# Routed experts in 16 blocks of 256 rows and 7 of 128, with the weights' splits spread over five half blocks

**Trace summary.** One profiled execution on the slowest core, in us unless ns is written; L12 is line 12 of the kernel. 1 busy time (PEld: TensorE's weight loads), 2 busy tenths in 40 slices (PEclk: granted clock), 3 DMA queues, 4 the chain that ended last, 5 costly groups with the idle time before them and its releaser, 6 DMA issues.

```text
span 2853.7 us, 33852 instructions
## 1 busy us (share of the span) xinstructions
PE 2544.4 (89%) x12002; PEld 1511.9 (53%) x12066; DVE 1866.7 (65%) x2241; ACT 1273.4 (45%) x2025; POOL 1383.1 (48%) x740
## 2 busy tenths in 40 slices
PE   5999849989988999998768788989988998999998
PEld 2454524444677999865223333333333333687776
DVE  4667875554655666556479888888978898722223
ACT  3443205531123655533456765665665444244333
POOL 0222238860040000061099999999999997122221
PEclk9999859999899999999989999999999899999999
DMA  6443683432063766561165676577567664200000
GB/s 219 137 144 100 84 110 87 94 104 89 12 233 132 248 239 237 183 193 54 64 172 162 169 190 188 169 192 217 173 185 193 172 209 160 100 1 15 15 1 30
DMA packets 281705, 390.52 MB, mean 137 GB/s; under 512 B 127152, under 2 KB 148656, under 8 KB 274128
## 3 DMA queue, kind: packets, MB, share of 16 engines
q1 hardware_dynamic: 271680, 341.28, 40.6%
q0 software_dynamic: 9296, 38.80, 5.5%
q10 hardware_dynamic: 576, 8.39, 0.7%
HBM read 314.74 MB, written 63.18 MB: 132 GB/s over the span
## 4 chain that ended last, share of the span: by engine, by line
PE 56%; DVE 15%; POOL 11%; issue 6%; SPq 4%; ACT 3%; DMA 3%; another core or an unknown queue 0%; PEldq 0%; DVEq 0%; ACTq 0%; POOLq 0%; PEld 0%
PE psum L1985 7%; POOL arena L772 5%; POOL arena L778 4%; PE psum L2163 4%; PE psum L2164 4%; PE psum L1932 4%; SPq L2239 3%; DVE psum L1523 2%; PE psum L2965 2%; PE psum L2778 2%; DVE arena L1523 2%; PE psum L1828 2%; PE psum L1830 2%; PE psum L1829 2%; PE psum L2136 2%
## 5 line engine op out<-in xcount | busy, mean ns | idle before, releaser
L772 POOL TENSOR_TENSOR arena<-arena 128x1024 f32<-128x1024 f32 x256 | 627.6, 2462 | 133.4 <-DVE arena L1508 82.8
L1985 PE MATMUL psum<-arena,cst 128*128 128x512 f32 x1024 | 504.8, 632 | 119.6 <-POOL arena L778 88.0
L1073 ACT ACTIVATE psum<-arena,negA 128x512 f32<-128x512 f32 x512 | 333.3, 682 | 268.0 <-DVE arena L1523 229.2
L1985 PEld LDWEIGHTS psum<-arena,cst 128*128 128x128 f32 x1024 | 191.8, 199 | 419.6 <-issue 196.2
L1523 DVE TENSOR_TENSOR_SCAN arena<-psum,arena 128x512 f32<-128x512 f32 x256 | 310.4, 1212 | 94.4 <-ACT psum L1073 70.8
L1523 DVE TENSOR_TENSOR_SCAN psum<-psum,arena 128x512 f32<-128x512 f32 x256 | 298.0, 1209 | 38.4 <-POOL arena L772 37.3
L778 POOL TENSOR_TENSOR arena<-arena 128x1024 f32<-128x1024 f32 x128 | 309.3, 2416 | 11.0 <-DVE arena L1523 11.0
L826 POOL TENSOR_TENSOR arena<-arena 128x512 f32<-128x512 f32 x64 | 92.3, 1443 | 324.2 <-ACT arena L1198 299.2
L1932 PE MATMUL psum<-arena 128*128 128x512 f32 x512 | 230.5, 593 | 1.3 <-PE psum L1932 0.8
L743 POOL DMA_INDIRECT arena<-o_scr,r_ix x32 | 35.1, 1097 | 371.1 <-DMA o_scr<-arena 361.8
L2327 POOL TENSOR_TENSOR arena<-arena,cst 128x512 f32<-128x512 f32 x64 | 77.0, 1232 | 278.2 <-DVE arena L2631 186.1
(11 more groups left out here) (352 smaller groups left out, 5124.4 us busy)
## 6 DMA issues: line engine op xcount, KB each, us to landing
arena<-bc_scr SPq DMA_DIRECT2D x256, 512.0 KB, 5.1
arena<-w_exp SPq DMA_DIRECT2D x23, 1408.0 KB, 6.0
arena<-in_gu SPq DMA_DIRECT2D x48, 512.0 KB, 4.4
arena<-in_inw SPq DMA_DIRECT2D x32, 512.0 KB, 4.3
arena<-in_dn SPq DMA_DIRECT2D x31, 512.0 KB, 6.8
x_scr<-arena SPq DMA_DIRECT2D x23, 512.0 KB, 6.3
arena<-x_scr SPq DMA_DIRECT2D x23, 512.0 KB, 7.4
o_scr<-arena SPq DMA_DIRECT2D x23, 512.0 KB, 6.0
```

Of the source, the lines that this page charges most:

```text
L772: nc.gpsimd.tensor_tensor(dB[:, k % 4], du[:, j:j + 2], BC[:, k % RING, 0].unsqueeze(1).broadcast_to([P, 2, T]), ALU.mult).then_inc(s["db_ ...
L1073: nc.scalar.activation(psum[:, bank], dt[:, b % 2, j + t], ACT.Exp, scale=negA2[:, at:at + 1]).then_inc(s["da_ok"], 1)
L1985: ins = mm(psum[:, t], ident, dB[:, k % 4, t], start=False, stop=(n == NS - 1), skip_group_check=True)
```

**Old kernel.**

| what | value |
|---|---|
| time, median of 3 | 2844.39 us (2835.4 to 2853.12) |
| profiled execution: time, span | 2855.45 us, 2853.7 us |
| TensorE matmul busy | 2544.4 us, 89% of the span |
| VectorE busy | 1866.7 us, 65% |
| ScalarE busy | 1273.4 us, 45% |
| GpSimd busy | 1383.1 us, 48% |
| matmuls of gate and up in the loop (L1828 to L1830), 46 half blocks | first start 887.5 us, last 1200.0 us |
| granted TensorE clock, mean of the span | 0.95 of full speed |

**Task.**

```
logits = x @ gate_weight.T
scores = softmax(logits)
topk_w, topk_idx = top_k(scores, 2)                  # 2 of E = 8 experts per token
combine = zeros((T, E)).at[arange(T)[:, None], topk_idx].add(topk_w)
gu = einsum('th,efh->tef', x, gate_up_weights)       # F = 352
act = silu(gu[..., :F]) * gu[..., F:]
y = einsum('tef,te,ehf->th', act, combine, down_weights)
sgu = x @ shared_gate_up.T
y = y + (silu(sgu[:, :Fs]) * sgu[:, Fs:]) @ shared_down.T
x = layernorm(x + y)
```

**Patch.** Of the 23 blocks, two in every three keep 256 rows and the third has 128 (`HALVES`), so there are 39 half blocks in place of 46. The full blocks come first in the scratch tensors and the short ones behind them (`ROW0`). An expert gets as many full blocks as its rows fill beyond a half, and a short block for what is left; where full blocks are left over, they are used in place of short ones. Three blocks are five half blocks, and the twelve pieces of their weights' splits follow a table (`PIECE_AT`): 3, 2, 2, 3 and 2 of them in a half block. All but the last piece of a half block now stand ahead of the half block's own work on ScalarE and VectorE, and the last one stands ahead of the next tokens' split.

```diff
 SC = NC0 - EC
 BLK = 2 * P
-NBLK = (2 * NTOK - E) // BLK + E
-NH = 2 * NBLK
+NPAIR = 2 * NTOK // BLK
+NBLK = NPAIR + E - 1
+NH = 2 * NPAIR + E - 1
+HALVES = [1 + (k % 3 < 2) for k in range(NBLK)]
+H0 = [sum(HALVES[0:k]) for k in range(NBLK + 1)]
+BLOCK_OF = [k for k in range(NBLK) for _ in range(HALVES[k])]
+ROW0 = [BLK * (2 * (k // 3) + k % 3) if k % 3 < 2 else BLK * NPAIR + P * (k // 3) for k in range(NBLK)]
+assert sum(HALVES) == NH and sorted(ROW0)[NPAIR - 1] == BLK * (NPAIR - 1)
 WGU = 2 * KT * FE
...
                 u = k % 2
                 if k >= 2:
-                    wait(sp, "bx_mm", 2 * (k - 1))
-                sp.dma_start(xr[:, u], x_scr[BLK * k:BLK * k + BLK].rearrange("(r p) c -> p r c", p=P)).then_inc(s[f"xr_in{u}"], 16)
+                    wait(sp, "bx_mm", H0[k - 1])
+                r, at = HALVES[k], ROW0[k]
+                sp.dma_start(xr[:, u, 0:r], x_scr[at:at + P * r].rearrange("(r p) c -> p r c", p=P)).then_inc(s[f"xr_in{u}"], 16)
 
             def store(k):
-                wait(sp, "bo_ok", 2 * k + 2)
-                sp.dma_start(o_scr[BLK * k:BLK * k + BLK].rearrange("(r p) c -> p r c", p=P), ob[:, k % 2]).then_inc(s[f"oo_out{k % 2}"], 16)
+                wait(sp, "bo_ok", H0[k + 1])
+                r, at = HALVES[k], ROW0[k]
+                sp.dma_start(o_scr[at:at + P * r].rearrange("(r p) c -> p r c", p=P), ob[:, k % 2, 0:r]).then_inc(s[f"oo_out{k % 2}"], 16)
 
...
                     act.wait_ge(s["sc_out"], 16 * 2 * NT)
                 if k >= 2 and j in (0, 2):
-                    wait(act, ("bu_mm", None, "bd_mm")[j], 2 * (k - 1))
+                    wait(act, ("bu_mm", None, "bd_mm")[j], H0[k - 1])
                 p, c0, c1 = piece[j]
...
 
             def rows_out(h):
-                k = h // 2
+                k = BLOCK_OF[h]
                 wait(act, "bd_mm", h + 1)
-                if k >= 2 and h % 2 == 0:
+                if k >= 2 and h == H0[k]:
                     wait(act, f"oo_out{k % 2}", 16 * (k // 2))
-                cp(ob[:, k % 2, h % 2], psum[:, 2 + h % 2]).then_inc(s["bo_ok"], 1)
+                cp(ob[:, k % 2, h - H0[k]], psum[:, 2 + h % 2]).then_inc(s["bo_ok"], 1)
 
...
             tokens_hi(0)
             for h in range(NH):
-                nx = h // 2 + 1
+                if h:
+                    for k, j in pieces(h)[:-1]:
+                        hi(k, j)
                 silu_b(h)
                 if h:
                     act_hi(h - 1)
-                if nx < NBLK:
-                    hi(nx, 2 * (h % 2))
+                    for k, j in pieces(h)[-1:]:
+                        hi(k, j)
                 if h == NH - 1:
                     round_x(2)
                 if h + 1 < NH:
                     tokens_hi(h + 1)
-                if nx < NBLK:
-                    hi(nx, 2 * (h % 2) + 1)
+                if h == 0:
+                    for k, j in pieces(h):
+                        hi(k, j)
                 if h:
...
                                     iota8.unsqueeze(1).broadcast_to([P, E, E]), ALU.is_gt))
             ch.link(v.tensor_reduce(nb_of, up, AX_X, ALU.add))
-            ch.link(v.tensor_tensor_scan(cb_of, ones8, nb_of, 0.0, ALU.mult, ALU.add))
-            ch.link(v.tensor_tensor(st_of, cb_of, nb_of, ALU.subtract))
+            pairs, singles, one_at, lim = rt[:, 64:72], rt[:, 72:80], rt[:, 80:96], rt[:, 96:97]
+            bound = rt[:, 104:120]
+            ch.link(v.scalar_tensor_tensor(out=up, in0=c_of.unsqueeze(2).broadcast_to([P, E, E]), scalar=-0.5,
+                                           in1=iota8.unsqueeze(1).broadcast_to([P, E, E]), op0=ALU.add, op1=ALU.is_gt))
+            ch.link(v.tensor_reduce(pairs, up, AX_X, ALU.add))
+            ch.link(v.tensor_tensor(singles, nb_of, pairs, ALU.subtract))
+            ch.link(v.tensor_scalar(pairs, pairs, float(BLK), None, ALU.mult))
+            ch.link(v.tensor_tensor_scan(cb_of, ones8, pairs, 0.0, ALU.mult, ALU.add))
+            ch.link(v.tensor_tensor_scan(one_at[:, 0:E], ones8, singles, 0.0, ALU.mult, ALU.add))
+            ch.link(v.tensor_tensor(one_at[:, E:2 * E], one_at[:, 0:E], singles, ALU.subtract))
+            ch.link(v.tensor_scalar(lim, cb_of[:, E - 1:E], -1.0 / BLK, float(NPAIR), ALU.mult, ALU.add))
+            ch.link(v.tensor_tensor(bound, one_at, lim.broadcast_to([P, 2 * E]), ALU.min))
+            ch.link(v.tensor_scalar(bound, bound, 0.0, None, ALU.max))
+            ch.link(v.tensor_tensor(bound, bound, one_at, ALU.add))
+            ch.link(v.scalar_tensor_tensor(out=bound, in0=bound, scalar=float(P), in1=cb_of[:, E - 1:E].broadcast_to([P, 2 * E]),
+                                           op0=ALU.mult, op1=ALU.add))
+            ch.link(v.tensor_copy(st_of, bound[:, 0:E]))
+            ch.link(v.tensor_tensor(nb_of, bound[:, E:2 * E], cb_of, ALU.subtract))
+            ch.link(v.tensor_tensor(c_of, cb_of, pairs, ALU.subtract))
             ch.link(v.tensor_tensor(cum, cum, tot_e, ALU.subtract))
-            ch.link(v.scalar_tensor_tensor(out=cum, in0=st_of.unsqueeze(2).broadcast_to([P, E, NT]), scalar=float(BLK), in1=cum,
-                                           op0=ALU.mult, op1=ALU.add))
+            ch.link(v.tensor_tensor(cum, cum, c_of.unsqueeze(2).broadcast_to([P, E, NT]), ALU.add))
             ch.link(v.tensor_tensor(tot_t, in_tile, cum.rearrange("p e t -> p t e"), ALU.add))
+            past = rt[:, 128:256].rearrange("p (t e) -> p t e", t=NT)
+            ch.link(v.tensor_tensor(past, tot_t, cb_of.unsqueeze(1).broadcast_to([P, NT, E]), ALU.is_ge))
+            ch.link(v.tensor_tensor(past, past, nb_of.unsqueeze(1).broadcast_to([P, NT, E]), ALU.mult))
+            ch.link(v.tensor_tensor(tot_t, tot_t, past, ALU.add))
             own = rt.rearrange("p (i t e) -> p i t e", i=2, t=NT)
             ch.link(v.tensor_tensor(own, hot, tot_t.unsqueeze(1).broadcast_to([P, 2, NT, E]), ALU.mult))
             slotf = cum.rearrange(flat)[:, 0:2 * NT]
             ch.link(v.tensor_reduce(slotf.rearrange("p (i t) -> p i t", i=2), own, AX_X, ALU.add))
             v.tensor_copy(slot_i, slotf).then_inc(s["sl_ok"], 1)
-            past = rt[:, 0:NBLK * E].rearrange("p (j e) -> p j e", j=NBLK)
-            ch.link(v.tensor_tensor(past, jota.unsqueeze(2).broadcast_to([P, NBLK, E]),
-                                    cb_of.unsqueeze(1).broadcast_to([P, NBLK, E]), ALU.is_ge))
+            row0 = jota.rearrange("p m j -> p (m j)")[:, 0:NBLK].unsqueeze(2).broadcast_to([P, NBLK, E])
+            past, more = rt[:, 0:NBLK * E].rearrange("p (j e) -> p j e", j=NBLK), rt[:, NBLK * E:NBLK * (E + 1)]
+            ch.link(v.tensor_tensor(past, row0, cb_of.unsqueeze(1).broadcast_to([P, NBLK, E]), ALU.is_ge))
             ch.link(v.tensor_reduce(eidf, past, AX_X, ALU.add))
+            ch.link(v.scalar_tensor_tensor(out=eidf, in0=past[:, :, E - 1], scalar=-float(E), in1=eidf, op0=ALU.mult, op1=ALU.add))
+            ch.link(v.tensor_tensor(past, row0, st_of.unsqueeze(1).broadcast_to([P, NBLK, E]), ALU.is_ge))
+            ch.link(v.tensor_reduce(more, past, AX_X, ALU.add))
+            ch.link(v.tensor_tensor(eidf, eidf, more, ALU.add))
             ch.link(v.tensor_scalar(eidf, eidf, float(E - 1), None, ALU.min))
...
             add_shared(1)
             for h in range(NH):
-                nx = h // 2 + 1
                 if h:
+                    for k, j in pieces(h)[:-1]:
+                        lo(k, j)
                     act_lo(h - 1)
+                    for k, j in pieces(h)[-1:]:
+                        lo(k, j)
                 act_b(h)
                 if h + 1 < NH:
                     tokens_lo(h + 1)
-                if nx < NBLK:
-                    lo(nx, 2 * (h % 2))
-                    lo(nx, 2 * (h % 2) + 1)
+                if h == 0:
+                    for k, j in pieces(h):
+                        lo(k, j)
             rest_x(2)
...
             return (i // 2, i % 2) if 0 <= i < 2 * (B - 1) else (None, None)
 
+        PIECE_AT = (((0, 2), (0, 3), (1, 0)), ((1, 1), (1, 2)), ((1, 3), (2, 0)), ((2, 1), (2, 2), (2, 3)), ((3, 0), (3, 1)))
+
+        def pieces(h):
+
+            at = [(3 * (h // 5) + k, j) for k, j in PIECE_AT[h % 5]]
+            return [(k, j) for k, j in at if 0 < k < NBLK]
+
         piece = ((P, 0, WGU // 2), (P, WGU // 2, WGU), (P, WGU, WGU + 2 * D), (FT, WGU + 2 * D, WALL))
...
 
             def gate_or_up_b(h, w):
-                u = h // 2 % 2
+                u = BLOCK_OF[h] % 2
                 bank, free, done = ((G_BANK, "bs_ok", "bg_mm"), (U_BANK, "ba_ok", "bu_mm"))[w]
                 if w == 0:
                     wait(pe, "bxl_ok", h + 1)
-                    wait(pe, "wl_ok", 4 * (h // 2) + 2)
+                    wait(pe, "wl_ok", 4 * BLOCK_OF[h] + 2)
                 if h == 0:
```

More of the change, by code:

```diff
@@ L234, in build @@
         w_exp = scratch("w_exp", (E, P, WGU))
-        x_scr = scratch("x_scr", (NBLK * BLK, D))
-        o_scr = scratch("o_scr", (NBLK * BLK, D))
```

(34 more changed lines are left out.)

**Effect.** The kernel now needs 1.2% less time.

| what | before | after |
|---|---|---|
| median | 2840.08 us (4 runs, 2835.40 to 2853.12) | 2808.79 us (4 runs, 2803.15 to 2817.44) |
| ratio to before, 95% interval | 1 | 0.9878 (0.9849 to 0.9907) |
| profiled execution: time, span | 2855.45 us, 2853.7 us | 2808.16 us, 2806.4 us |

The changed kernel is faster by 1.2%, 31.3 us by the medians. It was timed twice more, on other occasions beside other kernels: ratios 0.9918 (0.9891 to 0.9945) and 0.9916 (0.9891 to 0.9941), 20.3 and 20.5 us less by the medians.

The account below looks back on a forecast made before the run. TensorE was taken to bound the loop over half blocks: 46.8 us saved by seven fewer, less 16 for stalls, 3 for the slots' chain and 1 for late loads, gives 27 us less, 2817 us, range 2798 to 2838.

Parts of the forecast that it names:

- Seven half blocks at 6.68 us each: Loop over half blocks: removing seven of 46, each 6.68 us of TensorE's time, saves 46.8 us.
- Stalls of 0.4 to 0.6 us in four of five half blocks: Loop: VectorE's last piece and gated product delay the tokens' rest, so TensorE's next gate stalls; 2.1 us per five, 16 us.
- A chain for the slots that costs 3 us: Computation of the slots: its longer chain of small operations costs perhaps 3 us.
- Late weights' loads, 1 us: Loop: a weights' load landing late, with about 11 us of room where there were about 15, costs perhaps 1 us.
- the strongest way to the other side: Loop: weights' loads, three in 33.4 us, land 2 us late each; 22 cost 44 us, stalls stay, time near 2860 us.

**Why the prediction was right.**

**The result.** 2817 us was forecast, 27 us less than before, with a range of 2798 to 2838; 2808.79 us was measured, 31.3 us less, and 2819.84 and 2818.86 us when the changed kernel was timed again, 20.3 and 20.5 us less. The main cause is the one named: the loop's time is TensorE's, 6.69 us per half block, and there are seven fewer. The loop fell from 325.2 to 288.1 us. That is 46.8 us for the seven half blocks, less 11.6 us of stalls that the new order brought, plus 2.0 us at its start, 37.2 in all against 37.1 measured.

**Seven half blocks at 6.68 us each.** Right. It could be read from the profile before the change since the chain of waits in the loop was TensorE without a gap. It isn't right for any order, though: with 39 half blocks and the old order of the weights' pieces the loop took 313.7 us and the kernel 0.9993 (0.9978 to 1.0007) of before. The prediction treated the new order only as a price. It is also what makes the count pay, since a block of 128 rows leaves less time to have the next block's first two pieces ready: with the old order the gate waited for one of them.

**Stalls of 0.4 to 0.6 us in four of five half blocks, 16 us in all.** The forecast put the last weights' piece and the gated product ahead of the next tokens' rest on VectorE, so that TensorE's next gate waits. The mechanism was right, the size 4 us too high: 0.39, 0.50, 0.39, 0.37 and 0 us, 1.67 per five where 2.1 were forecast, 11.6 us over the loop. With the tokens' rest put ahead of the gated product on VectorE, three of the four stalls vanished (steps of 6.70 us) and one grew to 0.86 us; with one piece moved as well all were gone and the loop took 277.1 us. The forecast had counted the wait of the gate alone; the fourth stall was down's, for the rest of the gated product, behind two large pieces at the head of the half block. The new order in the old kernel of 46 half blocks gave steps of 7.09 and 6.69 us in turn, with two pieces in each, so it is the place of the long last piece and not the number of pieces.

**A chain for the slots that costs 3 us.** Neither confirmed nor refuted, and probably too low. The chain of small operations is 5.0 us longer. 96 more such operations in the kernel before, 19.7 us, cost 22.7 us (0.80%, 0.55 to 1.05), so in proportion 5.0 us would cost 4 to 7.5, an estimate. 24 more, 4.9 us, cost 0.22% with an interval that holds zero (-0.02 to 0.45%), and the stretch ahead of the loop grew by only 0.5 us. With the 19.7 us the way is plain: VectorE's next split stands behind the chain, and TensorE waits for it. The Trainium skill says of this in "Perfetto Trace Analysis", Tensor Engine Instruction (MATMUL, LD_WEIGHTS), that VectorE's, ScalarE's and GpSimd's execution queues are strictly in order. The traces agree: a split whose weights had landed at 746.7 us began at 811.8, when the chain had ended, and TensorE waited 18.8 us for it.

**Late weights' loads, 1 us, and the strongest way to the other side.** The loads were not late. With three blocks loaded per 33.5 us and no stall at all ScalarE's copies waited 0.2 us for one. The one load that is waited for, the second block's at the start of the loop, was waited for before the change too (6.3 us then, 4.6 after). That way rested on a landing time that no row showed to be near its limit.

**What wasn't in the sum.** At the start of the loop the tokens of half block 1 now go ahead of the copy that waits for the second block's weights. That gave 2.0 us, and with the copy put back ahead of them the loop took 290.1 us in place of 288.1. TensorE waited there 7.1 us in one piece before, and 1.4, 0.5 and 3.3 us after; behind the wait the granted clock was 0.50 for 10 us before and for 6.6 us after, and in one profile of the changed kernel it did not fall there at all, and the loop was 3 us shorter. Against this gain stands the scan of layer 1, which the change does not touch: 1093.9 to 1097.6 us (1095.0 on average) in four profiles of kernels with the loop of before, 1093.8 to 1107.4 (1100.8) in the ten others. So some 6 us of the loop's gain may be lost there; whether they are, and why, is open, since the ranges overlap. One part of the scatter is how two engines meet, as the last section shows. Another may be the clock: TensorE was busy for 945.0 us of the scan at a mean granted clock of 0.97 in the run with one of the shortest scans, and for 957.5 us at 0.95 in the run with the longest.

**The sum.** With measured terms it is 46.8 - 11.6 + 2.0 = 37.2 us, less 5.7 us by estimate for the chain, 31.5 us, and 25.5 if the 6 us of the scan are the change's. The three measurements gave 20.3 to 31.3 us, so up to 11 us of the two smaller ones aren't accounted for. That 27 us lies in the midst of them is in part luck: stalls put 4 us too high, a load's 1 us that was not there and 2 us of the start left out set off a chain that was probably put too low and a scan that may be longer.

**What to carry to other kernels.**

When work items get smaller under a double-buffered preparation, count for each step when its first use comes, and not only the throughput: here 15% fewer half blocks left the kernel's time where it was (0.9993) with the preparation in its old place, and made it 0.8 to 1.2% shorter with it moved. On an in-order engine put first what the bottleneck waits for next: swapping two operations of 0.5 and 0.7 us on VectorE, and moving one piece, took 11 us off the loop (288.1 to 277.1) with no work removed. The loop shows this clearly; in the kernel's time the gain over the changed kernel is clear of noise only against two of its three measurements. A removed wait shows the next one: after the swap a wait of down's, which had been 3.2 us in total, was 7.4.

**What the runs showed of the hardware that was not expected.**

In the scan, one and the same operation on VectorE (128x2048, both inputs in SBUF) took 2.4 to 4.1 us as a rule and 6.2 to 6.4 us once or twice in five of the 14 profiles, beside GpSimd's multiplications. Timelines of the kernel before and of the changed kernel run again, at the same point of the program; first VectorE's and then GpSimd's rows:

```profile
1659.03 3.48 DVE L1513 TENSOR_TENSOR arena<-arena 128x2048 f32<-128x2048 f32 x1
...
1657.98 2.37 POOL L778 TENSOR_TENSOR arena<-arena 128x1024 f32<-128x1024 f32 x1
1660.30 6.72 POOL L772 TENSOR_TENSOR arena<-arena 128x1024 f32<-128x1024 f32 x2
```

```profile
1613.25 6.36 DVE L1557 TENSOR_TENSOR arena<-arena 128x2048 f32<-128x2048 f32 x1
...
1612.80 2.36 POOL L792 TENSOR_TENSOR arena<-arena 128x1024 f32<-128x1024 f32 x1
1615.12 6.69 POOL L786 TENSOR_TENSOR arena<-arena 128x1024 f32<-128x1024 f32 x2
```

Two of GpSimd's multiplications took 4.68 us just ahead of the first timeline (1653.36) and 6.7 here. In the first, VectorE's operation ended 2.2 us after GpSimd's first one (1660.35 to 1662.51); in the second it came while one had just begun and ended 4.5 us after it (1615.16 to 1619.61), as if one more of GpSimd's had gone ahead. As far as the two timelines show, only the time of arrival differs, and VectorE's next operation begins that much later. The Trainium skill has the rule in "SBUF — State Buffer", Who interferes with whom: an instruction of VectorE with two inputs in SBUF contends with one of GpSimd that reads SBUF, and the shared ports over which they contend are an exclusive lock. The steps of about 2.4 us, one operation of GpSimd's, agree with it. There are seven such operations of VectorE in a run, and their sum (22.9 to 28.7 us over the 14 profiles) explains only part of the scan's 1093.8 to 1107.4 us.
